# Loading the statistics copy of x in pairs of chunks, and moving two groups of loads across a loop's end

## The chip, the cores and the metric

The kernel runs on one NeuronCore of a Trainium2 chip. The metric is device time of one execution in microseconds (us); smaller is better. The core has five instruction streams that run side by side and wait for each other on semaphores: TensorE (PE, matmuls), VectorE (DVE), ScalarE (ACT), GpSimd (POOL) and SyncE (SP, which only starts DMAs). ACT starts DMAs too. An engine takes its own stream strictly in order: while it waits for a semaphore, nothing behind that wait starts.

## The reference

x is (16, 64, 224, 224) in float32. Two layers run, each `x = x + L(gn(x))`, where gn normalizes groups of two channels by mean and variance over a whole image:

```
x = x + conv3x3(gn(x), weight * channel_mask * input_channel_mask) + bias * channel_mask
y = gn(x)
y[:, :16] = conv_kx1(conv_1xk(y[:, :16]) + b_h) + b_v        # depthwise, k = 31
x = x + gelu(conv1x1(y, w1) + b1)                            # gelu with the exact erf
```

The group means couple everything in an image: no pixel of the first layer's output is known before x's statistics are complete, and none of the second's before the statistics of the first's result are.

## The kernel before

An image's 224 rows are split in two halves of 112 rows, one on partitions 0 to 63, the other on 64 to 127, with a channel on each partition. A chunk is 4 rows of both halves; an image has CH = 28 chunks (0 to 27). One DMA carries one half of one chunk: 64 partitions of 4 rows, 3584 bytes in a row, 224 KB.

The work is a software pipeline over images with two alternating parts.

*The phase* (`phase(n, ...)`, 28 steps j = 0 to 27) does three things at once: the 3x3 convolution of image n+1 (`conv`), the 1x1 convolution, gelu and residual of image n (`mix`), and the gathering of statistics of x for image n+2 (`stats`). In a step, by engine:

- DVE: `conv_out(j)` (three instructions that take a convolved chunk out of PSUM and add x), `x1_stats(j)` (two bn_stats on it), `add(j+1)` (the residual sum of image n), then `chunk_stats` of chunk j+12 of image n+2 (two bn_stats).
- ACT: two activations that normalize chunk j+3 of image n+1 for the convolution, a load of x (`load_x`), a load for the statistics (`load_stats`), a store of a result, then the three instructions of `gelu(j+1)`.
- PE: the convolution of chunk j+2 (108 matmuls), then `mix(j+3)`, 8 matmul records. A mix waits for the gelu before it, which empties its PSUM bank.
- SP: `restore(j+2)` (the 16 split channels' rows come back from DRAM scratch once mix(j+2) has read their filtered form), a store, `load_d`, `load_x`, `load_stats`, every second step a `save` of the 16 split channels to scratch.

*The round trip* (`between(n, ...)`) stands between two phases. The second layer's 31-tap filters work on the 16 split channels in another layout: image rows on partitions. So those channels go to DRAM (`save`, in the phase), come back as 16 planes of 196 KB (`load_plane`, rows of 896 bytes), are normalized by ACT, filtered on PE in two directions, turned by ACT (`plane_turn`), taken out by DVE (`plane_out`), stored to DRAM, and loaded again in the first layout (`load_d`). Only then can mix(0) of the next phase start. Each of planes 0 to 3 goes to a buffer of its own; plane c+4 is asked for when PE has read plane c.

The statistics of x need all 28 chunks of an image on the chip once, apart from the loads for the convolution. Chunks 0 to 11 (SB = 12) are loaded and read in the round trip, chunks 12 to 27 in steps 0 to 15 of the phase. They have four homes of one chunk each, by k % 4: the two halves of `xs`, then the two halves of `gt` (round trip) or two places in `planes` (phase). SP loads the upper image half of each chunk, ACT the lower. `stat_used` counts the chunks that DVE has read; before it loads chunk k, an engine waits until chunk k-4 has been read. In the round trip DVE reads chunks 0 to 3 ahead of `plane_out(0)`, and chunks 4 to 7 one behind each of `plane_out(0)` to `plane_out(3)`, then 8 to 11 behind `plane_out(15)`.

Order in the streams around the change. SP's loop over images (14 turns) has the body `between(n)`, `phase(n)`: its jump back stands between the end of a phase and the round trip. ACT's, PE's and DVE's loops (13 turns) have the body `phase(n)`, `between(n+1)`: their jump stands between the end of a round trip and the next phase. The first round trip of these three and the last two phases are written out and have no jump. At the end of a phase SP issues the last six saves, a store, two loads, then jumps, waits until all saves have landed (`saved`) and until the image's statistics are read, and asks for planes 0 to 3; behind them come its halves of chunks 0 to 3. ACT issues its halves of chunks 0 to 3 as soon as it is through with the phase.

Of the kernel before, what the change touches and what calls it, by code (L numbers as in the profile page):

```python
# [16 lines left out]
def conv_preact_kernel(nc, x, w_co, w_ci, bias0, cmask, imask, k_v, k_h, b_h, b_v, w1t, b1,  # L17
# [35 lines left out]
    with ExitStack() as ctx:  # L53
# [141 lines left out]
        def early(m):  # L195


            return SA0 if isinstance(m, int) and m == 1 else SB

        def stats_home(m, k):  # L200
            return (first if k < early(m) else later)[k % 4]

        def stats_count(m, k):

            return 32 * (CH // 4 * (m - 1) + k // 4 + 1)
# [4 lines left out]
        both = (0, 1)  # L210

        def load_stats(eng, m, k, hs):
            eng.wait_ge(stat_used, m * CH + max(k, 3))
            if k in (early(m) + 2, early(m) + 3) and not (isinstance(m, int) and m == 1):
                eng.wait_ge(va_done, (m - 1) * SPLIT)
            for h in hs:
                r = HH * h + BL * k
                eng.dma_start(stats_home(m, k)[halves[h]], x[m][:, r:r + BL, :]).then_inc(s_in[k % 4], 16)

        def load_x(eng, m, c, hs):  # L220
            eng.wait_ge(evac_done, m * CH + c + 1)
# [10 lines left out]
        def _(sp):  # L232
# [8 lines left out]
            def load_d(j):  # L241
                for h in range(2):
                    r = HH * h + BL * j
                    sp.dma_start(x1[C * h:C * h + SPLIT, BL * j:BL * j + BL, :], d_dram[:, r:r + BL, :]  # L244
                                 ).then_inc(d_in[j % DR], 16)

            def restore(n, j):
                sp.wait_ge(mix_done, n * CH + j + 1)
                if j >= 4:
                    sp.wait_ge(sum_done, n * CH + j - 2)  # L250
                for h in range(2):
                    r = HH * h + BL * j
                    sp.dma_start(x1[C * h:C * h + SPLIT, BL * j:BL * j + BL, :], s_dram[:, r:r + BL, :]  # L253
                                 ).then_inc(r_in[j % 4], 16)

            def load_edge(m, h):
                sp.wait_ge(edge_z32[h], m)
                r = HH - h
                sp.dma_start(xe[halves[h], :], x[m][:, r, :]).then_inc(edge_in[h], 16)
# [52 lines left out]
            def phase(n, mix, conv, stats):  # L312
                m = n + 1
                ahead = SB if mix else SA0
                if mix:
                    for j in range(2):
                        restore(n, j)
                        load_d(j + 3)
                        if stats:
                            load_stats(sp, m + 1, ahead + j, (0,))  # L320
                for j in range(CH):
                    if mix and j + 2 < CH:
                        restore(n, j + 2)
                    if conv and j == CH - 1:
                        save(m, j - 1, 1)
                        save(m, j, 1)
                    if mix:
                        store(sp, n, j, 0)
                        if j + 5 < CH:
                            load_d(j + 5)  # L330
                    if conv:
                        if j + 6 < CH:
                            load_x(sp, m, j + 6, (0,))
                        elif stats:
                            if j + 6 == CH:
                                load_edge(m + 1, 1)
                            load_x(sp, m + 1, j + 6 - CH, (0,))
                            if j == CH - 1:
                                load_edge(m + 1, 0)
                    if stats and j + ahead + 2 < CH:  # L340
                        load_stats(sp, m + 1, j + ahead + 2, (0,))
                    if conv and j and j % 2 == 0:
                        save(m, j - 2, 2)
                    if not mix and j == 1:
                        skew_out()
                    if not mix and j == 3:
                        toe_back()

            def between(n, conv, stats):
                sp.wait_ge(saved, (n + 1) * 16 * (CH + 2))  # L350
                if conv:
                    sp.wait_ge(stat_used, (n + 2) * CH + 3)

                def load_plane(c):
                    sp.dma_start(zt[:, c % 4], s_dram[c:c + 1].rearrange("a (m p) w -> p (a m) w", m=2)
                                 ).then_inc(zt_in[c % 4], 16)

                for c in range(4):
                    load_plane(c)
                if stats:  # L360
                    for k in range(2):
                        load_stats(sp, n + 2, k, (0,))
                    for u in (0, 1):
                        sp.wait_ge(o_out[u], 1 + 32 * OU * n)
                    for k in range(2, 4):
                        load_stats(sp, n + 2, k, (0,))
                for c in range(SPLIT - 4):
                    sp.wait_ge(va_done, n * SPLIT + c + 1)
                    load_plane(c + 4)
                    if stats and c + 4 < PB:  # L370
                        load_stats(sp, n + 2, c + 4, (0,))
                if stats:
                    for k in range(PB, SB):
                        load_stats(sp, n + 2, k, (0,))
                for u in range(4):
                    sp.wait_ge(d_out[u], 1 + (n + 1) * 16 * QS)
                for j in range(3):
                    load_d(j)

            images(sp, phase, between)  # L380
            for u in range(4):
# [37 lines left out]
        def _(act):  # L419
# [28 lines left out]
            def phase(n, mix, conv, stats):  # L448
                m = n + 1

                def gelu(j):
                    act.wait_ge(mix_done, n * CH + j + 1)
                    if stats and j < 2:
                        act.wait_ge(stat_used, (m + 1) * CH + SB + 3)
                    act.wait_ge(o_out[j % 4], 1 + 32 * (OU * n + j // 4))
                    g, b = result(j), mix_bank(n, j)
                    nc.scalar.activation(flat(g[:, 0:2]), ps[:, b, 0:N], ACT.Gelu, bias=col(BU), scale=1.0)  # L457
                    for h in range(2):
                        ins = nc.scalar.activation(flat(g[halves[h], 2:4]), ps[halves[1 - h], b + 1, 0:N],  # L459
                                                   ACT.Gelu, bias=v[halves[h], BU:BU + 1], scale=1.0)  # L460
                    ins.then_inc(gelu_done, 1)

                if mix:
                    gelu(0)
                    if stats:
                        for k in range(SB, SB + 2):
                            load_stats(act, m + 1, k, (1,))
                for j in range(CH):
                    if conv:
                        if j + 3 < CH:  # L470
                            norm(m, j + 3)
                        elif stats:
                            norm(m + 1, j + 3 - CH)
                            if j + 3 == CH:
                                norm_edge(m + 1, 1)
                        if j == 4:
                            norm_edge(m, 0)
                    if conv and j + 6 < CH:
                        load_x(act, m, j + 6, (1,))
                    elif conv and stats:  # L480
                        load_x(act, m + 1, j + 6 - CH, (1,))
                    if stats and j + (SB if mix else SA0) + 2 < CH:
                        load_stats(act, m + 1, j + (SB if mix else SA0) + 2, (1,))
                    if mix and j:
                        store(act, n, j - 1, 1)
                    if mix and j + 1 < CH:
                        gelu(j + 1)
                if mix:
                    store(act, n, CH - 1, 1)
            def between(n, conv, stats):  # L490
                nc.scalar.activation(col(WARM), col(PW), ACT.Gelu)
                if stats:
                    for k in range(2):
                        load_stats(act, n + 2, k, (1,))
                    for u in (0, 1):
                        act.wait_ge(o_out[u], 1 + 32 * OU * n)
                    for k in range(2, 4):
                        load_stats(act, n + 2, k, (1,))
# [28 lines left out]
                        store_plane(c - 3)  # L527
                for c in range(SPLIT - 3, SPLIT):
                    store_plane(c)

            images_turned(act, phase, between)

# [195 lines left out]
        def _(dve):  # L728
            dve_ = nc.vector

            def chunk_stats(m, k):
                dve.wait_ge(s_in[k % 4], stats_count(m, k))
                half_stats(k, stats_home(m, k))

            def half_stats(k, chunk):
# [268 lines left out]
```

## Time and profile before

| what | value |
|---|---|
| median of 3 runs | 3925.54 us (3923.28 to 3942.63) |
| profiled execution, its own time | 3925.92 us |
| its span (first to last instruction) | 3924.1 us |
| TensorE clock, mean granted | 0.936 of full speed |
| busy: PE, DVE, ACT, POOL | 3352.8, 2892.1, 2168.3, 871.1 us |
| DMA queue of SP: packets, MB, share of 16 engines | 256644, 532.41, 51.2% |
| DMA queue of ACT | 165440, 349.67, 31.4% |

A share of busy time is a mean over phases and round trips, which have different limits; busy time by stretches, further down, separates them. In the views that follow, L12 is line 12 of the kernel, SPq and ACTq are the sequencers of SP and ACT (the time in which they issue a DMA), "issue" is time in which an engine waited for nothing that the profile shows, and xs, gt, planes, xt, work, x are the program's names for buffers on the chip. Each phase together with a round trip takes about 236 us, and 14 of the phases load statistics.

### The profile page before, as it was taken

How to read it: one execution, taken by the hardware profiler on the slowest of the kernel's cores; microseconds unless marked ns; L12 is line 12 of the kernel's file. 1: busy time of each engine (PE TensorE's matmuls, PEld its weight loads, DVE VectorE, ACT ScalarE, POOL GpSimd, SP SyncE). 2: the span in 40 equal slices, each digit the busy share in tenths (PEclk: the TensorE clock that was granted, in tenths of full speed). 3: DMA queues.
4: the chain of work that ended last, by engine and by line, in shares of the span. 5: the costliest groups of instructions: out<-in, count | busy, mean ns of one | idle time of the engine just before them, and what ended most of it. 6: DMA issues, size and time to landing. Idle time of an engine off the chain costs nothing.

```text
span 3924.1 us, 151494 instructions
## 1 busy us (share of the span) xinstructions
PE 3352.8 (85%) x60162; PEld 2481.2 (63%) x60162; DVE 2892.1 (74%) x4489; ACT 2168.3 (55%) x2834; POOL 871.1 (22%) x484
## 2 busy tenths in 40 slices
PE   1898979889798897979889798897979889798985
PEld 1566656657576576757667676566757666666770
DVE  5666858678596876959779596876959778585863
ACT  1335646556464655646556464655646556465655
POOL 0221313223131221312223131221312223131310
PEclk9998989989899898989989899998989989899995
DMA  9958889887888879889788898879889887886767
GB/s 216 226 129 233 240 214 262 214 243 229 221 257 223 244 222 238 247 213 266 216 242 227 228 259 220 250 220 233 247 216 266 217 244 225 230 253 181 215 175 200
DMA packets 422873, 892.69 MB, mean 227 GB/s; under 512 B 89412, under 2 KB 213444, under 8 KB 422084
## 3 DMA queue, kind: packets, MB, share of 16 engines
q1 hardware_dynamic: 256644, 532.41, 51.2%
q10 hardware_dynamic: 165440, 349.67, 31.4%
q8 instruction: 506, 8.29, 0.9%
q14 instruction: 283, 2.32, 0.2%
HBM read 569.77 MB, written 311.95 MB: 225 GB/s over the span
## 4 chain that ended last, share of the span: by engine, by line
PE 43%; DMA 19%; SPq 17%; issue 10%; DVE 8%; ACTq 2%; ACT 2%; DVEq 0%; POOL 0%; POOLq 0%
PE ps L599 31%; DMA x<-s_x_split 7%; PE ps L627 6%; DMA gt<-in_x 4%; SPq L253 4%; SPq L244 4%; PE ps L700 3%; PE ps L702 3%; DMA s_dw_out<-work 3%; SPq L238 3%; DVE x L866 2%; DMA planes<-s_x_split 2%; SPq L229 2%; DVE st L737 2%; SPq L224 2%
## 5 line engine op out<-in xcount | busy, mean ns | idle before, releaser
L599 PE MATMUL ps<-zh,wt 64*64 64x448 f16 (+1 forms) x34560 | 1845.5, 340 | 61.6 <-DVE x L866 42.3
L599 PEld LDWEIGHTS ps<-zh,wt 64*64 64x64 f16 x34560 | 1222.0, 108 | 586.6 <-issue 282.1
L395 POOL TENSOR_TENSOR zl<-z,zh 128x896 f16<-128x896 f32 x448 | 854.0, 1906 | 2740.0 <-ACT z L429 2733.4
L599 PE MATMUL ps<-zl,wt 64*64 64x448 f16 (+1 forms) x17280 | 1082.6, 338 | 7.2 <-issue 7.2
L599 PEld LDWEIGHTS ps<-zl,wt 64*64 64x64 f16 x17280 | 647.0, 107 | 179.2 <-issue 13.1
L426 ACT ACTIVATE zh<-xt,v 128x896 f16<-128x896 f32 x448 | 509.4, 1137 | 388.7 <-PE ps L599 173.5
L627 PE MATMUL ps<-x,w1n 64*64 64x448 f32 x3584 | 486.6, 608 | 243.8 <-DMA x<-s_dw_out 150.4
L866 DVE SCALAR_TENSOR_TENSOR x<-ps,v,xt 64x448 f32<-64x448 f32 x896 | 612.2, 683 | 13.4
L855 DVE SCALAR_TENSOR_TENSOR gt<-gt,v,x 128x896 f32<-128x896 f32 x224 | 340.6, 1521 | 265.1 <-DMA x<-s_x_split 264.5
L874 DVE BATCH_NORM_STATS2 st<-x 128x6 f32<-128x448 f32 x896 | 516.5, 618 | 15.5
L429 ACT ACTIVATE z<-xt,v 128x896 f32<-128x896 f32 x448 | 501.9, 1120 | 0.0
L855 DVE SCALAR_TENSOR_TENSOR work<-work,v,x 128x896 f32<-128x896 f32 x224 | 347.2, 1550 | 101.7 <-DMA x<-s_x_split 89.6
L503 ACT ACTIVATE planes<-planes,bc 112x448 f32<-112x448 f32 x256 | 192.7, 758 | 394.2 <-DMA planes<-s_x_split 358.5
L737 DVE BATCH_NORM_STATS2 st<-xs 128x6 f32<-128x448 f32 (+1 forms) x448 | 254.4, 613 | 185.1 <-DMA xs<-in_x 184.6
L457 ACT ACTIVATE gt<-ps,v 128x448 f32<-128x448 f32 x224 | 141.6, 632 | 445.3 <-PE ps L627 284.3
L627 PEld LDWEIGHTS ps<-x,w1n 64*64 64x64 f32 x3584 | 151.2, 144 | 355.2 <-issue 261.9
L863 DVE SCALAR_TENSOR_TENSOR x<-ps,v,xt 128x448 f32<-128x448 f32 x448 | 300.4, 671 | 57.7 <-PE ps L599 32.2
L945 DVE TENSOR_TENSOR work<-ps,dbias 112x448 f32<-112x448 f32 x256 | 157.9, 619 | 223.1 <-PE ps L702 159.1
L457 ACT ACTIVATE work<-ps,v 128x448 f32<-128x448 f32 x224 | 141.8, 633 | 308.1 <-issue 162.8
L700 PE MATMUL ps<-toe,planes 112*112 112x127 f32 x1024 | 220.6, 300 | 96.1 <-ACT pa L509 50.8
L459 ACT ACTIVATE work<-ps,v 64x448 f32<-64x448 f32 x448 | 282.1, 630 | 5.7
L459 ACT ACTIVATE gt<-ps,v 64x448 f32<-64x448 f32 x448 | 282.1, 630 | 5.7
(96 smaller groups left out, 2050.0 us busy)
## 6 DMA issues: line engine op xcount, KB each, us to landing
xt<-in_x SPq DMA_DIRECT2D x454, 224.0 KB, 4.3
xt<-in_x ACTq DMA_DIRECT2D x442, 224.0 KB, 4.3
xs<-in_x SPq DMA_DIRECT2D x244, 224.0 KB, 5.0
planes<-s_x_split SPq DMA_DIRECT2D x256, 196.0 KB, 4.0
s_dw_out<-work ACTq DMA_DIRECT2D x256, 196.0 KB, 3.8
x<-s_dw_out SPq DMA_DIRECT2D x896, 56.0 KB, 3.4
x<-s_x_split SPq DMA_DIRECT2D x896, 56.0 KB, 4.1
out_y<-gt ACTq DMA_DIRECT2D x224, 224.0 KB, 4.8
```

What stands on the lines that cost most here:

```text
L395: nc.gpsimd.tensor_tensor(zl[:, ring(c), 1:W + 1], z32[:, c % 2], zh[:, ring(c), 1:W + 1], ALU.subtract).then_inc(zl_done, 1)
L426: nc.scalar.activation(zh[:, ring(c), 1:W + 1], xt[:, c % XS], ACT.Identity, bias=col(NB1), scale=col(R1)).then_inc(zh_done, 1)
L429: nc.scalar.activation(z32[:, c % 2], xt[:, c % XS], ACT.Identity, bias=col(NB1), scale=col(R1)).then_inc(z32_done, 1)
L459: ins = nc.scalar.activation(flat(g[halves[h], 2:4]), ps[halves[1 - h], b + 1, 0:N], ACT.Gelu, bias=v[halves[h], BU:BU + 1], scale=1.0)
L599: ins = nc.tensor.matmul(ps[tile_of(h, g), conv_bank(c) + g, e * W:(e + nr) * W], wt[halves[h], hl, 3 * ky + kx, :], zz[halves[h], row:row ...
L627: ins = nc.tensor.matmul(ps[tile_of(h, g), mix_bank(n, j) + g, 0:N], w1n[halves[h], :], x1[halves[h], r:r + 2, :], start=True, stop=True)
L700: nc.tensor.matmul(o[:, m * H:m * H + BAND], planes[0][:, m * HH:(m + 1) * HH], band[:, PAD:TW], start=(m == 0), stop=False, skip_group_ch ...
L737: ins = dve_.bn_stats(st1[:, bass.ds(2 * k + r, 1), :].rearrange("p a s -> p (a s)"), chunk[:, 2 * r:2 * r + 2, :])
L855: dve_.scalar_tensor_tensor(result(j), result(j), col(B0), x1[:, BL * j:BL * j + BL, :], ALU.add, ALU.add).then_inc(sum_done, 1)
L863: dve_.scalar_tensor_tensor(flat(x1[:, r:r + 2, :]), ps[:, b, 0:N], col(SOUT), flat(xt[:, j % XS, 0:2, :]), ALU.mult, ALU.add)
L866: ins = dve_.scalar_tensor_tensor(flat(x1[half, r + 2:r + 4, :]), ps[halves[1 - h], b + 1, 0:N], v[half, SOUT:SOUT + 1], flat(xt[half, j % ...
L874: ins = dve_.bn_stats(st2[:, 2 * j + r, :], x1[:, BL * j + 2 * r:BL * j + 2 * r + 2, :])
```

## The change

`load_stats` is called for each k as before, but returns at once for odd k. For an even k one DMA carries chunks k and k+1 of a half: 64 partitions of 8 rows, 7168 bytes in a row, 448 KB. The four homes become two pairs (`stats_pair`): all of `xs` for k % 4 = 0, all of `gt` or of `planes` for k % 4 = 2. Before it loads a pair, an engine waits until chunk k-3 has been read, where it waited for chunk k-4 before. DVE reads chunk by chunk as before, but waits for the pair's semaphore for both.

Planes 0 to 3 are asked for at the end of step 27 of the phase, with the same waits, so ahead of SP's jump. What followed them in `between` (SP's halves of the statistics of chunks 0 to 3) stays in `between`, behind the jump.

The pair 12, 13 moves from the start of the phase to the end of the round trip: on SP behind the first three `load_d`; on ACT behind the last store of a plane, with a new wait for the landing of `load_d(0)` (`d_in[0]`), and so ahead of ACT's jump.

```diff
+        def stats_pair(m, k):
+            home = xs if k % 4 == 0 else gt if k < early(m) else planes
+            return home[:].rearrange("p a b w -> p (a b) w")
...
         def load_stats(eng, m, k, hs):
-            eng.wait_ge(stat_used, m * CH + max(k, 3))
-            if k in (early(m) + 2, early(m) + 3) and not (isinstance(m, int) and m == 1):
+
+            if k % 2 == 1:
+                return
+            eng.wait_ge(stat_used, m * CH + max(k + 1, 3))
+            if k == early(m) + 2 and not (isinstance(m, int) and m == 1):
                 eng.wait_ge(va_done, (m - 1) * SPLIT)
             for h in hs:
                 r = HH * h + BL * k
-                eng.dma_start(stats_home(m, k)[halves[h]], x[m][:, r:r + BL, :]).then_inc(s_in[k % 4], 16)
+                eng.dma_start(stats_pair(m, k)[halves[h]], x[m][:, r:r + 2 * BL, :]).then_inc(s_in[k % 4], 16)
...   SP, phase: the first step loses the loads of chunks 12 and 13, the last step gains
-                        if stats:
-                            load_stats(sp, m + 1, ahead + j, (0,))
+                        if j == CH - 1:
+                            sp.wait_ge(saved, (m + 1) * 16 * (CH + 2))
+                            if stats:
+                                sp.wait_ge(stat_used, (m + 2) * CH + 3)
+                            for c in range(4):
+                                load_plane(m, c)
...   SP, between
-                sp.wait_ge(saved, (n + 1) * 16 * (CH + 2))
-                if conv:
-                    sp.wait_ge(stat_used, (n + 2) * CH + 3)
-                for c in range(4):
-                    load_plane(c)
...
                 for j in range(3):
                     load_d(j)
+                if stats:
+                    for k in range(SB, SB + 2):
+                        load_stats(sp, n + 2, k, (0,))
...   ACT, phase
                     gelu(0)
-                    if stats:
-                        for k in range(SB, SB + 2):
-                            load_stats(act, m + 1, k, (1,))
...   ACT, end of between
+                if stats:
+                    act.wait_ge(d_in[0], 32 * (CH // DR * n + 1))
+                    for k in range(SB, SB + 2):
+                        load_stats(act, n + 2, k, (1,))
...   DVE
-                dve.wait_ge(s_in[k % 4], stats_count(m, k))
+                dve.wait_ge(s_in[k % 4 - k % 2], stats_count(m, k))
```

## Rows read from the trace of the kernel before

**Rows 1.** The page: the span, its first line.

```profile
span 3924.1 us, 151494 instructions
```

**Rows 2.** Stretches: length, busy of PE, PEld, DVE, ACT, POOL, clock, DMA, GB/s.

```profile
2172.00:2222.00 50.00, 32.30 (x256) 30.94 (x256) 22.67 (x40) 20.23 (x32) 0.00 (x0) 0.86 0.91 225
...
2250.00:2316.00 66.00, 64.01 (x1312) 45.72 (x1308) 63.59 (x86) 44.06 (x56) 20.18 (x11) 1.00 0.97 275
...
3642.00:3708.00 66.00, 66.00 (x1397) 46.89 (x1391) 58.84 (x71) 46.32 (x59) 20.89 (x12) 1.00 0.77 215
```

**Rows 3.** Chain of waits around one round trip's start: start us, us, what.

```profile
2163.25 0.58 SPq L238
...
2166.41 5.12 issue
...
2171.76 2.62 DMA planes<-s_x_split
...
2186.49 7.88 DMA gt<-in_x
```

**Rows 4.** The saves' line, L238: its last row, issue to landing.

```profile
DMA to landing us min/median/max: 1.8/4.5/10.2
```

**Rows 5.** SP's timeline in that round trip: start us, us, line, operation, tiles, count.

```profile
2171.76 1.87 SPq L355 DMA_DIRECT2D planes<-s_x_split  x4
2173.83 1.20 SPq L218 DMA_DIRECT2D xs<-in_x  x2
...
2179.96 0.51 SPq L218 DMA_DIRECT2D xs<-in_x  x1
```

**Rows 6.** DVE's timeline there and just after; brackets: idle before, releaser.

```profile
2178.29 2.26 DVE L737 BATCH_NORM_STATS2 st<-xs 128x6 f32<-128x448 f32 x4 [7.93 <-DMA xs<-in_x]
...
2190.75 1.15 DVE L737 BATCH_NORM_STATS2 st<-xs 128x6 f32<-128x448 f32 x2 [4.00 <-DMA xs<-in_x]
...
2194.39 1.15 DVE L737 BATCH_NORM_STATS2 st<-gt 128x6 f32<-128x448 f32 x2 [1.96 <-DMA gt<-in_x]
...
2213.00 0.62 DVE L945 TENSOR_TENSOR work<-ps,dbias 112x448 f32<-112x448 f32 x1 [2.77 <-DMA s_dw_out<-work]
...
2233.89 1.67 DVE L855 SCALAR_TENSOR_TENSOR gt<-gt,v,x 128x896 f32<-128x896 f32 x1 [2.17 <-DMA x<-s_x_split]
```

**Rows 7.** ACT's timeline there: the store of plane 9, the phase's first gelu.

```profile
2207.95 0.60 ACTq L513 DMA_DIRECT2D s_dw_out<-work  x1
...
2224.52 0.64 ACT L457 ACTIVATE gt<-ps,v 128x448 f32<-128x448 f32 x1 [12.27 <-PE ps L627]
```

**Rows 8.** The loop's own line L171 on ACT, there: count, ns, start us.

```profile
L171 ACTq COMPARE_BRANCH  x1: 54/54/54, 2216.7 to 2216.7; - x1
L171 ACTq FUSED_REGOPS  x1: 50/50/50, 2219.7 to 2219.7; - x1
```

**Rows 9.** ACT's timeline, step 6 of the phase after it.

```profile
2264.86 0.52 ACTq L218 DMA_DIRECT2D xs<-in_x  x1
...
2266.24 0.64 ACT L457 ACTIVATE work<-ps,v 128x448 f32<-128x448 f32 x1 [2.42 <-issue]
2266.88 1.27 ACT L459 ACTIVATE work<-ps,v 64x448 f32<-64x448 f32 x2
```

**Rows 10.** DVE's timeline at the same time.

```profile
2266.68 1.14 DVE L737 BATCH_NORM_STATS2 st<-xs 128x6 f32<-128x448 f32 x2
...
2269.83 1.15 DVE L874 BATCH_NORM_STATS2 st<-x 128x6 f32<-128x448 f32 x2
2271.61 1.67 DVE L855 SCALAR_TENSOR_TENSOR work<-work,v,x 128x896 f32<-128x896 f32 x1 [0.63 <-DMA x<-s_x_split]
...
2277.44 1.72 DVE L855 SCALAR_TENSOR_TENSOR gt<-gt,v,x 128x896 f32<-128x896 f32 x1
```

**Rows 11.** PE's and SP's timelines at the same time: mix(8), then restore(8).

```profile
2269.34 0.97 PE L627 MATMUL ps<-x,w1n 64*64 64x448 f32 x8
```

**Rows 12.** SP's timeline, the restore behind that mix.

```profile
2270.85 1.10 SPq L253 DMA_DIRECT2D x<-s_x_split  x2
```

More of the change, by code:

```diff
@@ L254, in restore, with load_plane @@
                                  ).then_inc(r_in[j % 4], 16)
+            def load_plane(m, c):
+                sp.dma_start(zt[:, c % 4], s_dram[c:c + 1].rearrange("a (m p) w -> p (a m) w", m=2)
+                             ).then_inc(zt_in[c % 4], 16)
             def load_edge(m, h):
@@ L349, in between @@
             def between(n, conv, stats):
-                sp.wait_ge(saved, (n + 1) * 16 * (CH + 2))
-                if conv:
-                    sp.wait_ge(stat_used, (n + 2) * CH + 3)
-                def load_plane(c):
-                    sp.dma_start(zt[:, c % 4], s_dram[c:c + 1].rearrange("a (m p) w -> p (a m) w", m=2)
-                                 ).then_inc(zt_in[c % 4], 16)
-                for c in range(4):
-                    load_plane(c)
                 if stats:
@@ L368, in between @@
                     sp.wait_ge(va_done, n * SPLIT + c + 1)
-                    load_plane(c + 4)
+                    load_plane(n, c + 4)
                     if stats and c + 4 < PB:
@@ L492, in between @@
                 if stats:
-                    for k in range(2):
-                        load_stats(act, n + 2, k, (1,))
+                    load_stats(act, n + 2, 0, (1,))
                     for u in (0, 1):
```

## The prediction

> **What bounds the kernel now.** I read the page first, for the span [rows 1], then busy time by stretches of one image and the next, then the chain of waits around a round trip, and last the timelines of SP, ACT, DVE and PE at the places that the chain names. The reader should see three regimes.
>
> In a round trip no engine is full: PE 32.30 of 50 us, DVE 22.67, while DMA is busy 0.91 [rows 2]. In the first part of a phase, where statistics are loaded and read, three things are nearly full together: DVE 63.59 of 66 us (96%), PE 64.01 and DMA 0.97 at 275 GB/s [rows 2]. In a phase that loads no statistics PE alone is full, 66.00 of 66 us, with DVE at 58.84 and DMA at 0.77 [rows 2]. So DVE has 66 - 63.59 = 2.41 us to give in that stretch: a cheaper transfer can gain no more there, while any wait that reaches DVE is paid.
>
> The chain shows what the planes wait for: SP issues the last save at 2163.25, jumps, sits 5.12 us from 2166.41 for its next instruction, and asks for plane 0 at 2171.76 [rows 3]. A save lands 4.5 us after its issue in the median [rows 4], so at 2167.75: the planes are asked for about 4.0 us late (nothing late, if the save takes the longest 10.2 us). Behind the planes the chain does not stay with them: it goes through a 7.88 us load of `gt` [rows 3], a statistics load, on which DVE waits, as it does three times there: 7.93, 4.00 and 1.96 us before 2178.29, 2190.75 and 2194.39 [rows 6]. As chunk_stats stands ahead of plane_out in DVE's stream, statistics that land late hold up planes that are ready.
>
> **The change part by part.** All is worked out per image on the profiled execution, whose own time, 3925.92 us, is 0.4 us from the median of the runs. 14 phases have both mix and statistics; SP's loop jumps back 13 times, ACT's 12 times.
>
> *Planes ahead of the jump.* Planes 0 to 3 gain 4.0 us. Their four issues take 1.87 us [rows 5], so SP now jumps near 2167.75 + 1.87 = 2169.6, and the jump is not gone: it stands ahead of SP's halves of statistics pairs 0 and 2. With the 5.12 us that it takes now they are asked for at about 2174.9, with the 3.0 us that ACT's jump takes (2216.7 to 2219.7 [rows 8]) at 2172.8, against 2173.83 now [rows 5]: 1.1 us later to 1.0 earlier. DVE's first read came 4.46 us after the request (2178.29 - 2173.83); the planes no longer share that time, but the first half-transfer is twice as long, so I keep 4.46. The pair 4, 5 now waits until chunk 1 is read, not chunk 0, half of 2.26 us = 1.1 us more [rows 6]; SP has plane 5 queued behind that wait, ACT the turning of plane 1. Against that, chunk 5 comes together with chunk 4, which saves part of the 4.00 us wait. Bounds for the end of the round trip: -4.0 (all of the planes' lead passes) to +2.2 (1.1 + 1.1). I take -0.4, near zero, since the rows nearest to the end are DVE's waits for statistics and not for planes: 13 x -0.4 = -5 us.
>
> *Late pairs of the round trip.* On ACT the store of plane 9 (2207.95 [rows 7]) stands behind the load of chunk 8, in future behind chunks 8 and 9: 224 KB more in its queue, which at 225 GB/s [rows 2] is 1.0 us, at half that rate 2.0. DVE waits for that store, 2.77 us before 2213.00 [rows 6]. The next stores have as many bytes ahead as now. Bounds 0 to 2.0; I take 0.4, since later stores end the stretch: 14 x 0.4 = 6 us.
>
> *Pair 12, 13 ahead of ACT's jump.* ACT's jump is over at 2219.7 [rows 8], 4.8 us before gelu(0) at 2224.52, which waited for mix(0) [rows 7]: today it is covered. With the new wait it starts after load_d(0) has landed, when mix(0) starts too. A mix is about 0.97 us [rows 11]; issue (0.5) and jump take 3.5, so gelu(0) comes 2.5 us later (4.6 with a jump of 5.12), and mix(1) and everything on PE behind it. The cover that is left: DVE waits 2.17 us for a restore before add(1) at 2233.89 [rows 6], and 0.9 MB of statistics are out of the way of those restores. Bounds 0 to 2.5; I take 0.5, as the restore and not gelu released DVE: 12 x 0.5 = 6 us.
>
> *A pair's wait in the phase.* This is the largest term. In step 6 ACT asks for chunk 20 at 2264.86 [rows 9]. The new wait is for chunk 17, which DVE finishes at 2266.68 + 1.14 = 2267.82 [rows 10]: ACT stands still for 2.96 us, with a store, gelu(7) and the next normalization queued behind. gelu(7) comes 2266.24 - 2264.86 = 1.38 us behind the load and takes 0.64 + 1.27 [rows 9], so it ends at 2271.11, not 2268.15. DVE would be free for add(7) at 2269.83 + 1.15 = 2270.98 and in fact started it at 2271.61, behind a restore [rows 10]: little lost there. But mix(8), at 2269.34 [rows 11], now waits for gelu(7), 1.8 us more, and ends at 2272.1; restore(8), issued at 2270.85 [rows 12], goes out at 2272.1 at the earliest, 1.25 us later. add(8) began at 2277.44 without idle time [rows 10], so the restore took at most 6.6 us. If it takes that again, DVE loses 1.25 us; if under 5.3 us, nothing. Bounds per even step: +0.13 + 1.25 = 1.4 above; below, the 2.41 idle us of DVE over 66 us, 5.3 pairs of steps, -0.45. I take 0.4, since DVE has next to no idle time and SP's queue is emptier when that restore goes out. In steps 2 to 12 this comes 6 times: 14 x 6 x 0.4 = 34 us. Odd steps lose an issue on both queues; that is time in which SP and ACT wait anyway.
>
> *Packets of 7168 bytes.* As many bytes as before; nothing on its own, given DVE's 96%.
>
> Sum: -5 + 6 + 6 + 34 = 41 us, and 3925.9 + 41 = 3967 us.
>
> **Rivals.**
> *The planes' lead passes (other side).* One mechanism: planes 0 to 3 are in before the statistics are asked for, so DMA does in time that stood idle what it did in a full stretch, and the round trip ends sooner. It decides at SP's jump: at 3.0 us or less the statistics are asked for earlier than now, at 5.12 later. For it speak the jump on the chain [rows 3] and DMA's 0.91 [rows 2]; against it DVE's waits [rows 6] and pair 4's later release. With 3.0 of the 4.0 us passed on 13 times and 0.1 us per even step (8 us): 3926 - 39 + 8 = 3895 us.
> *Costs covered.* The restore behind a delayed mix lands in 5.3 us, the jump and the late store stay hidden; what is left is -5 and up to 10 us: about 3928 us. For it: add(7) was waiting for a restore anyway [rows 10]. Against it: 96% [rows 2].
> *Costs uncovered.* 1.0 us per even step (84 us), 2.5 us for ACT's jump (30 us): about 4040 us. Against it: DMA has 0.9 MB less at the start of the phase.
> *The saves are pushed back.* ACT's halves of chunks 0 to 3 are in flight beside SP's last saves. If the larger pieces take twice the share while both wait, 448 KB pass ahead of the saves, at 225 GB/s [rows 2] 2.0 us, 13 times, on top of the sum: 3993 us. It would show as a later landing than the 4.5 us of [rows 4]. The Trainium skill, DMA: Bandwidth & Descriptors, section Queues, rings and completion order, says that each DMA engine goes round the queues that have work and changes at packet borders. No row of this trace shows a piece of 7168 bytes against one of 3584 in the other queue.
>
> **How the numbers follow.** Forecast 0.35 (own range 3945 to 3990), lead passes 0.27, covered 0.20, uncovered 0.10, saves pushed back 0.08. Two runs of this kernel that differ by less than 0.5% (20 us) can't be told apart: faster than 3906 is 0.27, within 3906 to 3945 0.20, slower 0.35 + 0.10 + 0.08 = 0.53. The range takes in the faster rival's value and the larger part of the uncovered one: 3890 to 4015 us.
>
> **What would show it.** Planes 0 to 3 asked for directly behind the landing of the saves, then a gap of 3 to 5 us on SP, then pairs 0 and 2; DVE's first statistics of a round trip no earlier after the saves than now. On ACT a load of a pair right behind the end of DVE's read of chunk k-3 in every even step, with gelu behind it; mix(8) about 2 us closer to add(8); DVE's idle time before add released by restores or by gelu. gelu(0) about 4 us behind the start of mix(0). The prediction is wrong if ACT's wait in even steps costs DVE nothing, if DVE's statistics in the round trip start with the planes, or if the time falls below 3906 us.

## The result: 4.9% slower, and the profile after

| | before | after |
|---|---|---|
| median | 3924.4 us | 4121.9 us (4117.7 to 4128.7) |
| ratio of the times | | 1.0491, 95% interval 1.0463 to 1.0519 |
| profiled execution: TensorE clock, busy DMA of SP's and ACT's queue | 0.936, 51.2%, 31.4% | 0.915, 48.9%, 29.9% |

The forecast of 3967 us had the sign, with a fifth of the size; 4122 lies above its range, and above its dearest rival (4040).

Where the 197 us lie, as means over 12 equal images of each trace (us, counted from the instructions' starts and the DMAs' landings):

| interval | before | after | more, times | us |
|---|---|---|---|---|
| planes 0 to 3 asked for, behind the saves' landing | 3.1 | 0.2 | | |
| saves landed to mix(0), with 0.4 for the saves themselves | 55.3 | 58.5 | 3.6 x 13 | 47 |
| mix(0) to gelu(0) | 2.0 | 7.3 | 5.3 x 12 | 63 |
| add(4) to add(16), six even steps | 75.4 | 81.4 | 6.0 x 14 | 84 |

That is 194 of 197. The 5.3 us of the head are never made good: add(4) comes 34.7 us behind mix(0) in place of 29.3. The first two stretches of [rows 2], at the same places of an image (the first from the request for plane 0, the second from 27.5 us behind mix(0)):

```profile
2290.00:2340.00 50.00, 35.76 (x301) 34.00 (x294) 17.72 (x33) 19.58 (x32) 0.00 (x0) 0.90 0.84 205
2376.00:2442.00 66.00, 60.21 (x1240) 46.10 (x1236) 53.17 (x77) 37.46 (x48) 17.98 (x10) 0.97 0.88 251
```

In the phase the three things that were nearly full now all have idle time: DVE has 53.17 us busy of 66 (63.59 before), PE 60.21 (64.01), DMA 0.88 (0.97). No resource became a bound here; the order of the work did. DVE's fall is not idle time alone: from add(4) to add(16) an add took 1.42 us in the mean, 1.66 before (1.13 to 2.79 in both kernels), while the take-outs from PSUM (0.68 us) and the bn_stats (0.61 to 0.62) kept their lengths. So a part of its 96% before was longer adds; why some adds take longer, no run shows. The table of waits says which order (engine and line that waited, for whom, us in total, times, longest). Before:

```profile
ACT gt L457 <- issue: 129.3, 73, 2.9
PE ps L627 <- ACT gt L459: 72.7, 34, 2.4
DVE st L737 <- DMA xs<-in_x: 184.6, 54, 10.8
```

After, the same lines of the program (8 numbers on):

```profile
ACT gt L465 <- issue: 402.4, 57, 20.4
DVE st L745 <- DMA xs<-in_x: 209.1, 38, 11.2
PE ps L635 <- ACT gt L467: 209.0, 67, 8.2
DVE gt L863 <- ACT gt L467: 132.6, 31, 12.0
```

ACT's gelu is late for no reason that stands in its own operands ("issue"); PE's mix waits for gelu three times as long; DVE's add, which hardly ever waited for a gelu, waits 132.6 us for it, most of that at add(0) of each image, where it waits 11.0 us (6.6 before, for a restore).

*The round trip* (SP, then DVE; they answer [rows 5] and [rows 6]; the saves landed at 2289.7):

```profile
2289.76 1.90 SPq L264 DMA_DIRECT2D planes<-s_x_split  x4
2295.54 0.53 SPq L225 DMA_DIRECT2D xs<-in_x  x1
2296.41 0.47 SPq L225 DMA_DIRECT2D gt<-in_x  x1
2297.03 0.49 SPq L264 DMA_DIRECT2D planes<-s_x_split  x1
2302.42 0.49 SPq L225 DMA_DIRECT2D xs<-in_x  x1
```

```profile
2300.03 2.21 DVE L745 BATCH_NORM_STATS2 st<-xs 128x6 f32<-128x448 f32 x4 [8.92 <-DMA xs<-in_x]
2302.33 2.21 DVE L745 BATCH_NORM_STATS2 st<-gt 128x6 f32<-128x448 f32 x4
2304.46 0.61 DVE L953 TENSOR_TENSOR work<-ps,dbias 112x448 f32<-112x448 f32 x1
2309.46 1.15 DVE L745 BATCH_NORM_STATS2 st<-xs 128x6 f32<-128x448 f32 x2 [4.39 <-DMA xs<-in_x]
2310.53 0.61 DVE L953 TENSOR_TENSOR work<-ps,dbias 112x448 f32<-112x448 f32 x1
```

The planes go out at the landing, then comes the jump, and the first statistics are read 10.3 us behind the landing all the same. Pair 4, 5 is asked for at 2302.42, when chunk 1 is read, and read at 2309.46, 7.0 us later; plane_out(1) stands behind that read.

*The head of a phase* (ACT, and the loop's line on ACT; they answer [rows 7] and [rows 8]):

```profile
2348.69 0.48 ACTq L225 DMA_DIRECT2D xs<-in_x  x1
2356.27 0.63 ACT L465 ACTIVATE gt<-ps,v 128x448 f32<-128x448 f32 x1 [20.45 <-issue]
```

```profile
L171 ACTq COMPARE_BRANCH  x1: 54/54/54, 2349.3 to 2349.3; - x1
L171 ACTq FUSED_REGOPS  x1: 50/50/50, 2356.0 to 2356.0; - x1
```

ACT jumps at 2349.3, 0.7 us behind the start of mix(0), and is there at 2356.0. The jump takes 6.7 us, not 3.0, and gelu(0) follows at once. Over all turns the gap is 6.6 us in the median (4.4 to 6.9) against 2.95 (2.75 to 3.6) before.

*An even step* (ACT, PE, SP, DVE in turn; it answers [rows 9] to [rows 12]):

```profile
2387.53 0.48 ACTq L225 DMA_DIRECT2D planes<-in_x  x1
2388.86 0.63 ACT L465 ACTIVATE gt<-ps,v 128x448 f32<-128x448 f32 x1 [4.57 <-issue]
```

```profile
2391.01 1.39 PE L635 MATMUL ps<-x,w1n 64*64 64x448 f32 x8 [2.33 <-ACT gt L467]
2392.11 2.54 PE L607 MATMUL ps<-zh,wt 64*64 64x448 f16 x24
```

```profile
2399.60 0.82 SPq L260 DMA_DIRECT2D x<-s_x_split  x2
```

```profile
2406.99 1.15 DVE L863 SCALAR_TENSOR_TENSOR work<-work,v,x 128x896 f32<-128x896 f32 x1 [4.81 <-DMA x<-s_x_split]
```

DVE finishes chunk 15 at 2387.4; ACT's load goes out at 2387.53, gelu(5) behind it. mix(6) waits, and PE with it, 2.33 us. The convolution behind it, mix(7), restore(7) at 2399.60 and add(7) follow, and DVE idles 4.81 us. The granted clock there (behind the length of the stretch and the busy time of five engines, PE first):

```profile
2388.00:2391.00 3.00, 0.68 (x16) 0.21 (x9) 2.95 (x6) 2.09 (x4) 0.00 (x0) 1.00 0.87 227
2391.00:2395.00 4.00, 3.99 (x41) 2.54 (x45) 3.97 (x6) 3.75 (x5) 1.83 (x1) 0.57 0.92 282
2395.00:2399.00 4.00, 4.00 (x86) 3.22 (x81) 3.36 (x7) 2.16 (x2) 1.18 (x1) 1.00 0.74 193
```

PE was busy 0.68 us of the 3, and in the next 4 us the granted clock is 0.57, close to the lower level, 1.2 of 2.4 GHz: 24 matmuls take 2.54 us (1.35 with the clock at 1.00, further down the same timeline). So this wait of PE was paid a second time. Not every one was. ACT's load goes out about 0.16 us behind the end of DVE's read of chunk k-3 in each even step from 2 to 10, but PE does not stand still in each: between add(4) and add(16) of 12 images, 34 mixes waited over 0.8 us for a gelu (none before). Behind 15 of them the next 4 us had a clock of 0.50 to 0.65, behind 19 the full clock.

### The profile page after: what moved, and what is told of

It reads as the page before. It is cut to its first block, busy times and chain, and to the rows that moved or that the text cites. A ratio compares the mean times of both kernels' runs of the same rounds, so it can differ in the third digit from the quotient of the medians.

```text
span 4126.9 us, 150051 instructions
## 1 busy us (share of the span) xinstructions
PE 3387.7 (82%) x60162; PEld 2567.2 (62%) x60162; DVE 2835.1 (69%) x4489; ACT 2151.6 (52%) x2834; POOL 877.6 (21%) x484
## 2 busy tenths in 40 slices
DMA packets 389246, 892.44 MB, mean 216 GB/s; under 512 B 82692, under 2 KB 206724, under 8 KB 388484
## 3 DMA queue, kind: packets, MB, share of 16 engines
q1 hardware_dynamic: 239444, 532.39, 48.9%
q10 hardware_dynamic: 149040, 349.66, 29.9%
## 4 chain that ended last, share of the span: by engine, by line
PE 44%; DMA 23%; issue 10%; DVE 10%; SPq 7%; ACTq 3%; ACT 3%; DVEq 0%; POOL 0%; POOLq 0%
PE ps L607 32%; DMA x<-s_x_split 8%; PE ps L635 6%; DMA s_dw_out<-work 4%; DMA gt<-in_x 3%; DMA planes<-s_x_split 3%; DVE st L745 3%; PE ps L708 2%; PE ps L710 2%; DVE x L874 2%; DMA s_x_split<-x 2%; DVE gt L863 2%; DMA xs<-in_x 2%; SPq L251 1%; SPq L260 1%
## 5 line engine op out<-in xcount | busy, mean ns | idle before, releaser
L607 PE MATMUL ps<-zh,wt 64*64 64x448 f16 (+1 forms) x34560 | 1867.7, 342 | 45.6 <-DVE x L874 23.7
L607 PEld LDWEIGHTS ps<-zh,wt 64*64 64x64 f16 x34560 | 1271.2, 109 | 525.2 <-issue 248.0
L635 PE MATMUL ps<-x,w1n 64*64 64x448 f32 x3584 | 497.4, 619 | 384.8 <-ACT gt L467 209.0
L607 PEld LDWEIGHTS ps<-zl,wt 64*64 64x64 f16 x17280 | 662.4, 108 | 169.7 <-issue 15.6
L863 DVE SCALAR_TENSOR_TENSOR gt<-gt,v,x 128x896 f32<-128x896 f32 x224 | 325.2, 1452 | 319.3 <-DMA x<-s_x_split 177.4
L863 DVE SCALAR_TENSOR_TENSOR work<-work,v,x 128x896 f32<-128x896 f32 x224 | 316.8, 1414 | 231.1 <-DMA x<-s_x_split 206.4
```

Of the source, the lines that this page charges most:

```text
L607: ins = nc.tensor.matmul(ps[tile_of(h, g), conv_bank(c) + g, e * W:(e + nr) * W], wt[halves[h], hl, 3 * ky + kx, :], zz[halves[h], row:row ...
L635: ins = nc.tensor.matmul(ps[tile_of(h, g), mix_bank(n, j) + g, 0:N], w1n[halves[h], :], x1[halves[h], r:r + 2, :], start=True, stop=True)
L863: dve_.scalar_tensor_tensor(result(j), result(j), col(B0), x1[:, BL * j:BL * j + BL, :], ALU.add, ALU.add).then_inc(sum_done, 1)
```

## Experiments

The theory from this comparison: three costs that add up, ACT's wait in even steps, ACT's long jump at the head, the pairs in the round trip. The rival: the longer packets weigh on DMA, and so on every restore. Gains and losses in us are differences of ratios, times 3924.

**Packet size.** `two_pieces`, the changed kernel with

```diff
-eng.dma_start(stats_pair(m, k)[halves[h]], x[m][:, r:r + 2 * BL, :]).then_inc(s_in[k % 4], 16)
+for u in range(2):
+    r = HH * h + BL * (k + u)
+    eng.dma_start(stats_home(m, k + u)[halves[h]], x[m][:, r:r + BL, :]).then_inc(s_in[k % 4], 16)
```

> The changed kernel, with its waits and its order, but each half of a pair asked for as two DMAs of 4 rows, so with packets of 3584 bytes. Theory W: the time stays, 4122 us, within 20 either way (one issue of 0.5 us more on ACT in an even step). Rival P: packets of 7168 bytes took 465 ns in the mean where two of 3584 take 382, 18% less for each statistics byte; with the smaller ones the time falls to below 4060 us.

DVE waits for both pieces as before (its count is doubled). 4121.6 us, 1.0473 (1.0438 to 1.0509), the same as the changed kernel. The rival falls: the size of a packet is nothing by itself here. Nor are restores slower: from issue to landing, restores 4 to 16 took 5.2 us in the mean in the changed kernel and 6.0 before.

**ACT's wait alone, SP's wait alone.** Both are the kernel before, with single loads, of which one engine asks for two in every even step of the phase. `act_wait_only`:

```diff
-if stats and j + (SB if mix else SA0) + 2 < CH:
-    load_stats(act, m + 1, j + (SB if mix else SA0) + 2, (1,))
+k = j + (SB if mix else SA0) + 2
+if stats and k < CH and j % 2 == 0:
+    if mix:
+        act.wait_ge(stat_used, (m + 1) * CH + k + 1)
+    load_stats(act, m + 1, k, (1,))
+    load_stats(act, m + 1, k + 1, (1,))
```

> The kernel before (3924.4 us) with one thing: in the phase ACT asks for its halves of two chunks (two single loads) in every even step, behind a wait for chunk k-3, and for none in odd steps. SP is as before. If ACT's wait with a gelu behind it carries the even steps alone: 6 x 1.0 us x 14 = 84, 4008 us. From the run with SP asking for all (2.8 of 6.0 us between add4 and add16 came back): about half, 2.8 x 14 = 39, 3963 us. If it costs nothing by itself: 3924 us.

4023.3 us, 1.0236 (1.0207 to 1.0266): 93 us from this one wait, nearest to the first of the three expectations. `sp_wait_only` does the same to SP's halves:

> The kernel before (3924.4 us) with the other half: in the phase SP asks for its halves of two chunks in every even step behind a wait for chunk k-3, ACT is as before. If SP's wait, with a save and the next restore queued behind it, is the rest of the even steps: 3.2 x 14 = 45, 3969 us. If SP's wait costs nothing, as SP stands waiting for a mix anyway: 3924 us, and then the two waits must cost together what neither costs alone.

```diff
-if stats and j + ahead + 2 < CH:
-    load_stats(sp, m + 1, j + ahead + 2, (0,))
+if stats and j + ahead + 2 < CH and (j % 2 == 0 or not mix):
+    load_stats(sp, m + 1, j + ahead + 2, (0,), 2 if mix else 1)   # two chunks, wait for k-3
```

3921.9 us, 0.9975 (0.9957 to 0.9993): nothing lost. The same wait costs 93 us on one stream and nothing on the other.

**What is queued behind it.** `act_behind_gelu` is `act_wait_only` with its loads, wait and all, behind `gelu(j + 1)`:

```diff
 if mix and j + 1 < CH:
     gelu(j + 1)
+if stats and k < CH and j % 2 == 0:
+    if mix:
+        act.wait_ge(stat_used, (m + 1) * CH + k + 1)
+    load_stats(act, m + 1, k, (1,))
+    load_stats(act, m + 1, k + 1, (1,))
```

> The run act_wait_only (4023 us) with one move: ACT's two loads of an even step, with their wait for chunk k-3, stand behind gelu(j+1), not ahead of it. If the price is the gelu that stands queued behind the wait (gelu, mix, restore, add), it goes: 3935 us, at most 3960 if the next normalization, which is now what is queued, has no slack. Rival: it is the statistics, asked for later, on which DVE then waits; they are asked for later still, so 4023 us or more.

3952.0 us, 1.0031 (1.0015 to 1.0047): 80 of the 93 us are gone, though statistics are asked for later still. PE's waits for a gelu, `act_wait_only` first, then `act_behind_gelu`:

```profile
PE ps L631 <- ACT gt L459: 109.0, 66, 3.0
PE ps L631 <- ACT work L459: 98.7, 56, 3.2
```

```profile
PE ps L631 <- ACT gt L459: 71.5, 32, 2.4
PE ps L631 <- ACT work L459: 24.0, 16, 2.2
```

207.7 us against 95.5: 112 us less of PE waiting, and 80 us less time. It is the gelu behind the wait. That it acts by way of PE is read from the traces: from add(4) to add(16) `act_wait_only` takes 79.8 us an image, 4.3 more than the kernel before; PE idles 3.3 us more there and a granted clock of 0.989 instead of 0.998 costs 0.7. DVE idles 9.0 us more, twice what is lost. In `act_behind_gelu` the stretch takes 76.2 us, with PE idle 1.0 us more than before.

**ACT freed by giving SP its halves.** `sp_both_in_phase` is the changed kernel with

```diff
 ACT, phase
-if stats and j + (SB if mix else SA0) + 2 < CH:
-    load_stats(act, m + 1, j + (SB if mix else SA0) + 2, (1,))
 SP, phase
-    load_stats(sp, m + 1, j + ahead + 2, (0,))
+    load_stats(sp, m + 1, j + ahead + 2, both)
```

> The changed kernel, with both halves of the pairs of the phase asked for by SP, so that ACT has neither the load nor its wait in a step. Theory W (ACT stands still for chunk k-3 with a gelu queued behind, the mix waits for that gelu, the restore for the mix, the add for the restore): add4 to add16 took 81.4 us against 75.4 before, 1.0 us per even step, so 14 x 6 x 1.0 = 84 us come back: 4038 us, or up to 4060 if SP's own wait for chunk k-3 and one more issue of 0.55 us put off its restores. Rival P (longer packets slow every restore): unchanged, 4122 us.

4100.5 us, 1.0403 (1.0376 to 1.0431): 35 us back, less than half of what was expected. add(4) to add(16) falls from 81.4 to 78.6, not to 75.4. SP now puts 896 KB into its queue in an even step, ahead of the next restore, and the trace shows that restore late: odd restores from 5 to 15, which stand behind such a load, land 7.5 us after their issue (6.3 in the changed kernel, 5.9 before), even ones 5.2 (4.3, 6.1). That this is the whole of the rest no run shows. As a remedy the place behind gelu is better.

**The head.** `pair12_back` puts pair 12, 13 back at the start of the phase on both queues and drops the wait for `load_d(0)`; `pair12_sp` leaves it at the end of the round trip and lets SP ask for both halves:

```diff
 ACT, end of between (both kernels)
-if stats:
-    act.wait_ge(d_in[0], 32 * (CH // DR * n + 1))
-    for k in range(SB, SB + 2):
-        load_stats(act, n + 2, k, (1,))
```

> The changed kernel (4121.9 us), with the pair 12, 13 asked for where it was before: SP in the first step of the phase, ACT behind gelu(0), no wait for load_d(0) ahead of ACT's jump. Theory J (the jump of ACT, now behind that wait and that load, puts off the first two gelus): the head of a phase, 5.25 us from mix(0) to gelu(0) more than before, goes back, 12 x 5.25 = 63 us, so about 4059 us. Rival P (it is the bytes and the longer packets that press on DMA, wherever they stand): nothing, 4122 us, or later by the 1 MB that is back at the start of the phase.

> The changed kernel (4121.9 us) with both halves of pair 12, 13 asked for by SP at the end of the round trip; ACT has neither the wait for load_d(0) nor the load ahead of its jump. If the lateness of ACT's jump is the price: gelu(0) again 2.0 us behind mix(0), 5.25 x 12 = 63 us back, 4059 us, or better than the kernel with the pair back in the phase (4083 us), as 1 MB is out of the phase. If what makes the jump long (6.5 us against 2.9) is the 0.9 MB in flight, whoever asked for it: gelu(0) at 3 to 5 us, and 4080 to 4110 us.

4082.8 us, 1.0370 (1.0345 to 1.0395), and 4077.3 us, 1.0365 (1.0329 to 1.0400): 47 and 49 us back, not 63. gelu(0) is again 2.0 us behind mix(0) in both, but a part goes to restores: in the first add(1) comes 13.5 us behind mix(0) (11.35 in the kernel before), in the second add(0) comes at 8.2 (4.3): SP issues restore(0) 1.8 us behind mix(0) as before, but it lands at 8.2 (4.3), behind the pair in SP's queue. `jump_late_no_load` is `pair12_sp` with only ACT's wait for `load_d(0)` back, and no load behind it:

```diff
+if stats:
+    act.wait_ge(d_in[0], 32 * (CH // DR * n + 1))
```

> The run pair12_sp (4077 us; SP asks for both halves of pair 12, 13) with ACT's wait for load_d(0) ahead of its jump put back, and no load behind it. Separates a jump that begins late from a jump that is made longer. If the jump keeps its 2.9 us: gelu(0) near 3.5 us behind mix(0), 1.5 us x 12 = 18 us, 4095 us. If loads in flight make it 6 us or more, whoever asked for them: gelu(0) at 6 to 7 us and 4110 to 4125 us.

4093.9 us, 1.0393 (1.0370 to 1.0416), an interval that overlaps the one without the wait, so the price of the wait alone is not told apart from nothing (gelu(0) comes 2.9 us behind mix(0), 0.9 later than before); the length of the jump itself can be told. In one turn (the loop's line on ACT, then its first gelu):

```profile
L171 ACTq COMPARE_BRANCH  x1: 54/54/54, 2333.6 to 2333.6; - x1
L171 ACTq FUSED_REGOPS  x1: 50/50/50, 2336.0 to 2336.0; - x1
```

```profile
2336.31 0.63 ACT L465 ACTIVATE gt<-ps,v 128x448 f32<-128x448 f32 x1 [13.06 <-PE ps L633]
```

2.4 us here, 2.66 in the median of all turns; with the load of 448 KB on ACT's own queue just ahead of it, 6.6. The pair's bytes were the same in both, only that SP asked for all of them here: it is ACT's own load ahead of ACT's jump that makes the jump long. By what means, no run shows.

**The round trip.** `planes_only` is the kernel before with the planes moved and nothing else.

> The kernel before (3924.4 us), with nothing changed but planes 0 to 3, asked for in the last step of the phase, ahead of SP's jump. The statistics stay single chunks. By the prediction (the statistics behind the jump, not the planes, are what DVE waits for) within 20 us of 3924. If the lead of the planes passes, 3.0 us of it 13 times: 3885 us. If it is this edit that makes the round trip 3.2 us longer: 3966 us.

3927.7 us, 0.9979 (0.9960 to 0.9998): no lead passes, and no harm is done. The planes are asked for 0.1 us behind the saves' landing (3.1 before), and the round trip takes 55.7 us (55.3). `rt_single` is the changed kernel with chunks 0 to 11 one at a time, as before (`single = k < early(m)`):

```diff
-if k % 2 == 1:
+if k % 2 == 1 and not single:
     return
-eng.wait_ge(stat_used, m * CH + max(k + 1, 3))
+eng.wait_ge(stat_used, m * CH + max(k if single else k + 1, 3))
```

> The changed kernel (4121.9 us) with chunks 0 to 11, those of the round trip, asked for one at a time with the wait for chunk k-4, as before; the phase keeps its pairs. If the pairs make the round trip longer (58.5 us from the saves' landing to mix(0) against 55.3): 13 x 3.2 = 42 us back, 4080 us, and pa(1), pa(3) of ACT at 11.7 and 18.1 us behind the saves, not 14.0 and 21.7. Rival, that the planes ahead of SP's jump or the pair 12, 13 at its end do it: 4122 us.

4078.0 us, 1.0365 (1.0335 to 1.0395): 49 us back, and the round trip at 54.5 us. So it is the pairs. Two kernels say by what. `rt_pairs_later` asks for pairs 4 and 6 one plane later on both queues (the line below, on SP and ACT), so that neither plane 5 nor the turning of plane 1 stands behind the wait. `rt_own_landing` keeps the pairs' waits and order, but each chunk has a load and a semaphore of its own. The first, then the second:

```diff
-if stats and c + 4 < PB:
-    load_stats(sp, n + 2, c + 4, (0,))
+if stats and 4 <= c + 3 < PB:
+    load_stats(sp, n + 2, c + 3, (0,))
```

```diff
+for u in range(2 if single else 0):
+    for h in hs:
+        r = HH * h + BL * (k + u)
+        eng.dma_start(stats_home(m, k + u)[halves[h]], x[m][:, r:r + BL, :]).then_inc(s_in[k % 4 + u], 16)
```

> The changed kernel (4121.9 us), with pairs 4, 5 and 6, 7 asked for one plane later on both queues (SP behind plane 5 and 7 instead of 4 and 6, ACT behind the turning of plane 1 and 3). If the round trip is longer because SP's plane 5 and ACT's turning of plane 1 stand behind a wait for chunk k-3: most of 3.2 us comes back, 13 x 2 to 3 = 26 to 39 us, 4083 to 4096 us. If it is longer because a pair lands as a whole and late, it gets worse: 4122 us or more.

> The changed kernel (4121.9 us) with the order and the waits of its pairs, but chunks 0 to 11 as two loads of 4 rows that each signal for themselves, so that DVE reads chunk 4 when chunk 4 has landed and not when 4 and 5 have. In the changed kernel DVE reads chunk 4 at 20.2 us behind the saves' landing, before at 16.3, and plane_out(1) stands behind that read (21.3 against 17.4). If it is the landing as a whole: chunk 4 near 17.5 to 18.5 us, the round trip 55.5 to 56.5 us instead of 58.5, 13 x 2 to 3 = 26 to 39 us, 4083 to 4096 us. If it is that the pair is asked for a chunk later: chunk 4 near 20, 4115 us or more.

4119.1 us, 1.0451 (1.0424 to 1.0478), and 4068.9 us, 1.0353 (1.0328 to 1.0378). The first overlaps the changed kernel, with the round trip at 58.3 us: the planes and turns freed from the wait gave nothing that can be told. It does not price that wait by itself, as the pairs are also asked for later and chunk 4 is read 21.5 us behind the saves' landing (20.2 in the changed kernel). The second gives all of it back, the round trip at 54.7. DVE in each, `rt_pairs_later` first:

```profile
2309.89 1.15 DVE L745 BATCH_NORM_STATS2 st<-xs 128x6 f32<-128x448 f32 x2 [5.51 <-DMA xs<-in_x]
2310.96 0.61 DVE L953 TENSOR_TENSOR work<-ps,dbias 112x448 f32<-112x448 f32 x1
```

```profile
2259.55 1.15 DVE L758 BATCH_NORM_STATS2 st<-xs 128x6 f32<-128x448 f32 x2 [1.87 <-DMA xs<-in_x]
2260.71 0.62 DVE L966 TENSOR_TENSOR work<-ps,dbias 112x448 f32<-112x448 f32 x1
```

DVE stands 5.51 us for chunk 4 in the one and 1.87 in the other, with plane_out(1) behind it. In the means, chunk 4 is read 16.6 us behind the saves' landing, against 20.2 in the changed kernel and 16.3 in the kernel before. The first pair counts too: chunk 0 is read at 10.9 us in the changed kernel, 9.7 in `rt_own_landing`, 9.8 before. `two_pieces` tells the signal from the size of the loads: it has the same loads of 4 rows in the round trip, with one signal for two, and there chunk 4 is read at 19.9 us and the round trip takes 57.3. A pair that signals as a whole makes DVE wait for chunk 5 before it reads chunk 4.

**All together.** `all_three_mended` is the changed kernel with single chunks in the round trip, pair 12, 13 back in the phase, and ACT's pairs of the phase behind gelu. `mended_pair12_later` moves SP's half of pair 12, 13 behind restore(1) as well:

```diff
 for j in range(2):
     restore(n, j)
     load_d(j + 3)
-    if stats:
-        load_stats(sp, m + 1, ahead + j, (0,))
+if stats:
+    load_stats(sp, m + 1, ahead, (0,))
```

> The changed kernel with its three costs taken out at once: chunks 0 to 11 one at a time, pair 12, 13 back at the start of the phase, and ACT's pairs of the phase behind gelu. What stays of the change: planes 0 to 3 ahead of SP's jump, and pairs in packets of 7168 bytes in the phase. If 44 + 41 + 93 us are the whole account: 3925 to 3950 us, no different from the kernel before. If the parts hide one another or a fourth cost is there: 3960 us or more. If planes and packets are worth something once nothing hides it: 3905 or less.

> The run all_three_mended (3964.5 us) with SP's half of pair 12, 13 asked for behind restore(1) and load_d(4), not between restore(0) and restore(1). There add(1) came 14.45 us behind mix(0), against 11.35 in the kernel before, waiting for a restore. If the 448 KB that pass ahead of restore(1) are the 33 us left: add(1) near 11.5 to 12 us, 13 x 2.5 to 3 = 33 to 39 us, 3925 to 3932 us. If it is the 7168-byte packets or ACT's own half that press on the restores: 3955 us or more.

3964.5 us, 1.0085 (1.0061 to 1.0110), and 3958.6 us, 1.0057 (1.0039 to 1.0074). 159 of the 193 us that the ratio makes are back, so the three costs are the bulk of it; 22 to 33 us stay. They lie in the first four steps: add(4) is 31.9 and 31.6 us behind mix(0), against 29.3. In the first run add(1) waits for its restore (14.45 us behind mix(0)); in the second add(1) comes at 12.4, but add(2) at 19.4 (19.75 in the first, 17.2 in the kernel before), so the later place freed add(1) and hardly anything behind it. The two intervals overlap, and whether the pair's size or its place costs this is open.

`planes_and_sp_pairs` puts together the two edits that cost nothing by themselves, on the kernel before:

> The kernel before with the two edits that cost nothing by themselves: planes 0 to 3 ahead of SP's jump (0.9979 of before) and SP's halves of the phase asked for two at a time in even steps (0.9975). ACT, DVE, the round trip's statistics and chunks 12, 13 are as before. If the two small gains are real and add up: 0.9955, some 18 us under before. If each is noise: 0.997 to 1.003.

3931.3 us, 1.0008 (0.9991 to 1.0025): their small gains do not show together. No kernel here is faster than the one before by more than 0.3%.

## Why the prediction was wrong, step by step

*Planes ahead of the jump* (-0.4 us, bounds -4.0 to +2.2): right that their lead (3.1 us, not 4.0) doesn't pass, since DVE waits for statistics (`planes_only`). Wrong in the sum, outside the bounds: +3.6. The pair's wait was priced by its later release, 1.1 us, and the rest was set off: "chunk 5 comes together with chunk 4, which saves part of the 4.00 us wait". The failed step is that sentence. DVE needs chunk 4 first, and now gets it with chunk 5; `rt_own_landing` measures that, over all pairs of the round trip, at 54 us.

*Late pairs of the round trip* (+0.4, bounds 0 to 2.0): not separated by a run. plane_out(8) to mix(0) grew from 20.3 to 21.2 us, but it stays at 21.0 in `rt_own_landing`, where the whole round trip is as short as before, so it is not what decided.

*Pair 12, 13 ahead of ACT's jump* (+0.5, bounds 0 to 2.5): +5.3. Two parts failed. The jump was taken at 3.0 us, at most 5.12, and took 6.6. And the cover was sought on DVE alone. DVE's wait for a restore before add(1) did take up 2.0 us: that add comes 3.0 us later. But mix(1) waits for gelu(0), and PE made up nothing: mix(1) to mix(4) start 5.3 to 5.6 us later, and by add(4) the delay is whole again, 5.4 us. The smaller step to "2.5 us later" was off as well: gelu(0) started 2.0 us behind mix(0), not 0.97, so its own 3.5 us make 1.5.

*A pair's wait in the phase* (+0.4 per even step, 34 us): the links from ACT's wait to gelu and mix were right, and the term mis-sized: 93 us, 1.1 per even step if six steps bear all of it, inside its bounds of -0.45 to 1.4 (some 60 of the 93 lie between add(4) and add(16)). The failed step is the price: the working followed gelu and mix on to DVE, and priced only DVE's loss. That mix(8) starts 1.8 us later is time in which PE stands, and the same paragraph of stretches had PE at 64.01 of 66 us [rows 2]. The low clock behind some of these waits came on top, 0.7 of 4.3 us in `act_wait_only`.

*Packets*: 0, and `two_pieces` agrees. The range ended at 4015, short of the value of its own dearest rival, 4040.

Of the rivals, "costs uncovered" came nearest: its 1.0 us per even step is nearly what was measured, its 2.5 us for the jump is half, and the round trip is missing in it. The rival of the saves pushed back fell: the saves land 0.4 us later, counted from the start of DVE's last take-out (9.75 against 9.34), not 2.0. The rule beside it, from the Trainium skill, DMA: Bandwidth & Descriptors, section Queues, rings and completion order, that a DMA engine goes round the queues and changes at packet borders, is neither borne out nor refuted: no view here shows the packets of two queues in turn. "Lead passes" fell with `planes_only`, "covered" with `act_wait_only`.

## What to carry to other kernels

Before two transfers are joined into one, ask who reads the first half and who waits in line with the request: the reader then waits for both halves, and every instruction behind the asking engine's wait is late, which was free on SP and cost 93 us on ACT, where a gelu stood behind it. A wait on an engine with slack must be followed until it comes to an engine without: here ACT's reached PE at 97% before it reached DVE. Idle time covers a delay only on the engine that has it: here DVE made up 2.0 us at add(1), and the delay came round by PE all the same.

## What the runs showed of the hardware

- A loop's jump on ACT took 2.66 us (`jump_late_no_load`) to 3.6 us (`all_three_mended`) in the median of a run with no load asked for just ahead of it, 2.95 in the kernel before. It took 6.6 us with one DMA of 448 KB on ACT's own queue 0.6 us ahead of it, and 4.9 with two of 224 KB (`two_pieces`). The same bytes asked for by SP left it at 2.8 (`pair12_sp`). SP's jump went the other way, from 5.05 us in the median, behind six saves, a store and two loads, to 3.5 once it stood behind the saves' landing and four planes.
- A mix that kept PE waiting for 2.33 us was followed by 4 us at a granted clock of 0.57. Between add(4) and add(16) this happened behind 15 of 34 waits of over 0.8 us in the changed kernel, and behind 5 of 38 in `act_wait_only`.
- The add on DVE took 1.13 to 2.79 us for the same shape, in both kernels.
- Packets of 7168 bytes instead of 3584 changed the number of packets (389246 in the changed kernel, 422860 in `two_pieces`) and not the time.
